# Moving stack transfers, norms and weight preparation between engines in a three-layer transformer kernel, with a new order of steps

## The diff under test

- The first third of the stack's transfers (six a turn) is issued by SyncE instead of ScalarE; SyncE now issues all twelve.
- The pass `(x - mean) * rstd` of the four layer norms is done by VectorE; GpSimd still computes `rstd` by a power, and VectorE waits for it.
- The clears and the preparation of weights, which VectorE did between turns 0 and 1, are spread: VectorE clears rows of two key tiles after `A_norm` of turn 0, and sets ones and scales the weights after `A_v` of turn 0; GpSimd clears `osum`, `x3`, `negs_b`, `x2_old`, a part of `wkv_all` and rows of `qT` after its part of `A_norm`.
- `ORDER` is a new permutation of the same steps.

```diff
 ORDER = steps("""
-    B_vw:0 B_v:0 B_krope B_qn:0 A_norm B_q:0 B_krT B_out B_kn:0 F1_norm B_q:1 B_v:1 B_rank A_t:0 B_w:0 F1_xT
-    A_t:1 B_qn:1 B_vw:1 F1_h:0 B_max1:0 A_t:2 A_t:3 B_kn:1 B_max1:1 A_t:4 B_pos B_q:2 F1_h:1 B_max1:2 B_wn:0
-    B_q:3 B_max1:3 B_sel F1_h:2 B_wn:1 B_max1:4 B_max1:5 B_gate F1_out B_max1:6 B_max1:7 B_ks A_t:5 B_max1:8
-    B_max1:9 A_t:6 B_w:1 A_t:7 A_t:8 B_max1:10 B_max1:11 A_pv:0 A_t:9 A_xT B_m1 B_max3:0 B_soft B_max3:1 A_t:10
-    B_vs B_ksT A_t:11 B_max3:2 B_w:2 B_t1:0 B_max3:3 B_max3:4 B_t1:1 B_t1:2 B_w:3 B_max3:5 B_pv1:0 A_pv:1 B_t1:3
-    B_sm1:0 B_t1:4 B_t1:5 A_o B_max3:6 B_pv1:1 B_max3:7 A_yT B_t1:6 A_out F0_norm B_max3:8 B_t1:7 B_t1:8 B_sm1:1
-    B_max3:9 B_keep B_t1:9 B_pv1:2 B_s2T:0 F0_xT B_sm1:2 B_max3:10 B_s2T:1 B_max3:11 F0_h:0 F0_h:1 B_t1:10
-    F0_h:2 B_t1:11 B_m3 B_s2:0 F0_out B_n2:0 B_norm A_qk B_pv1:3 A_v B_t3:0 B_t3:1 B_t3:2 B_s2:1 B_t3:3 B_sm1:3
-    B_t3:4 B_n2:1 B_pv3:0 B_t3:5 B_sm3:0 B_t3:6 A_max:0 A_max:1 B_pv3:1 A_max:2 B_sm3:1 B_t3:7 A_max:3 A_max:4
-    B_t3:8 A_max:5 A_max:6 B_pv3:2 A_max:7 A_max:8 A_x B_xT B_sm3:2 B_small A_max:9 B_p2:0 B_p2:1 B_t3:9 B_t3:10
-    B_rms B_imp A_max:10 B_pv2:0 B_t3:11 A_max:11 B_nT B_pv2:1 B_pv3:3 A_m B_sm3:3
+    B_krope B_v:0 A_norm B_qn:0 B_q:0 B_qn:1 A_t:0 B_out A_t:1 A_xT F1_norm B_krT B_q:1 A_t:2 B_kn:0 B_rank
+    B_w:0 F1_xT A_t:3 A_t:4 B_vw:0 B_v:1 F1_h:0 A_t:5 B_kn:1 B_max1:0 B_vw:1 B_max1:1 F1_h:1 B_keep B_wn:0 B_q:2
+    B_max1:2 A_t:6 B_pos B_max1:3 B_q:3 F1_h:2 B_sel B_max1:4 B_wn:1 B_max1:5 B_gate F1_out B_max1:6 B_max1:7
+    B_ks A_t:7 A_t:8 B_max1:8 B_max1:9 B_w:1 B_max1:10 B_ksT B_max1:11 B_vs A_pv:0 A_t:9 B_m1 B_max3:0 B_soft
+    B_s2T:0 A_t:10 B_w:2 A_t:11 B_max3:1 B_t1:0 B_s2T:1 B_max3:2 B_w:3 B_t1:1 B_max3:3 A_pv:1 A_v B_max3:4 A_o
+    B_max3:5 B_t1:2 B_t1:3 B_max3:6 B_t1:4 A_yT B_t1:5 A_out B_max3:7 B_pv1:0 B_max3:8 F0_norm B_pv1:1 B_t1:6
+    B_t1:7 B_max3:9 B_max3:10 A_x F0_xT B_sm1:0 B_sm1:1 B_t1:8 B_t1:9 B_s2:0 B_max3:11 F0_h:0 B_n2:0 B_t1:10
+    B_t1:11 B_m3 F0_h:1 A_qk F0_h:2 B_pv1:2 B_t3:0 B_t3:1 B_s2:1 B_sm1:2 F0_out B_t3:2 B_pv1:3 B_t3:3 B_norm
+    B_t3:4 B_pv3:0 B_n2:1 B_sm1:3 B_t3:5 B_sm3:0 B_t3:6 B_pv3:1 A_max:0 A_max:1 B_t3:7 A_max:2 B_sm3:1 B_t3:8
+    A_max:3 A_max:4 B_pv3:2 A_max:5 B_sm3:2 A_max:6 B_xT A_max:7 B_p2:0 B_small A_max:8 B_p2:1 B_rms B_t3:9
+    A_max:9 B_t3:10 B_t3:11 B_imp B_pv2:0 B_nT A_max:10 A_max:11 B_pv2:1 B_pv3:3 A_m B_sm3:3
 """)
...
                 def stack(_):                                    # SyncE
-                    for third, (q_parts, k_parts) in list(enumerate(STACKED))[1:]:
+                    for third, (q_parts, k_parts) in enumerate(STACKED):
                         sp.wait_ge(*at(i, "split", third + 1))
...
                     ins.then_inc(s["act_used"], 1)               # ScalarE, A_qk
-                    act.wait_ge(*at(i, "split", 1))
-                    for stacks, of, parts in ((qTa, 0, STACKED[0][0]), (kTa, 1, STACKED[0][1])):
-                        for part in parts:
-                            act.dma_start(stacks[DA * part:DA * (part + 1), :, :], thirds[:, 0, of, :]).then_inc(s["stacked"], 16)
...
-            def prepare_rest():
+            def clear_rows():                                    # VectorE
-                for rows in (k1T, kwT, qT):
+                for rows in (k1T, kwT):
                     ins = dve.memset(rows[SB:P, :, :], 0.0)
                 ins.then_inc(s["set_dve"], 1)
                 dve.wait_ge(s["set_dve"], 2)
-                dve.memset(wkv_all[0:QL, :, :, :], 0.0)
-                for data in (x3, negs_b, osum, x2_old):
-                    dve.memset(data[:, :, :], 0.0)
-                dve.wait_ge(s["set_pool"], 1)
+
+            def prepare_rest():
+                for keys in (k1T, kwT):
+                    dve.memset(keys[SB:SB + 1, :, :], 1.0)
+                dve.wait_ge(s["set_pool"], 4)
                 dve.wait_ge(s["rest_loaded"], 16 * len(REST))
...
-                for keys in (k1T, kwT):
-                    dve.memset(keys[SB:SB + 1, :, :], 1.0)
                 dve.tensor_scalar(wimp_all[:, :], wimp_all[:, :], wimp[:, 0:1], None, ALU.mult).then_inc(s["set_dve"], 1)
                 dve.wait_ge(s["set_dve"], 3)
+
+            in_first_turn = {"A_norm": clear_rows, "A_v": prepare_rest}
...
-                def norm(name, x):
-                    dve.wait_ge(*at(i, "xn", begun("xn", (name, 0))))
+                def norm(name, x, dst):                          # VectorE
...
                     dve.tensor_scalar(var[:, 0:TB], mv[:, :, 1], LN_EPS, None, ALU.add).then_inc(s["var"], 1)
+                    dve.wait_ge(*at(i, "rstd", done("rstd", name)))
+                    for tb in range(TB):
+                        ins = dve.tensor_scalar(dst[:, tb, :], x[:, tb, :], mv[:, tb, 0:1], rstd[:, tb:tb + 1],
+                                                ALU.subtract, ALU.mult)
+                    ins.then_inc(s["xn"], 1)
...
                 for name, n in walk.order:
                     if name in part_of:
                         part_of[name](n)
+                    if i == 0 and name in in_first_turn:
+                        in_first_turn[name]()
...
+            def clear_rest():                                    # GpSimd
+                for data in (osum, x3, negs_b, x2_old):
+                    ins = pool.memset(data[:, :, :], 0.0)
+                ins.then_inc(s["set_pool"], 1)
+                pool.wait_ge(s["set_pool"], 2)
+                pool.memset(wkv_all[0:QL, :, :, :], 0.0).then_inc(s["set_pool"], 1)
+                pool.wait_ge(s["set_pool"], 3)
+                pool.memset(qT[SB:P, :, :], 0.0).then_inc(s["set_pool"], 1)
+                pool.wait_ge(s["set_pool"], 4)
...
-                def normalise(name, n, x, dst):
-
-                    rsqrt(name, n)
-                    pool.wait_ge(*at(i, "rstd", done("rstd", name)))
-                    for tb in range(TB):
-                        ins = pool.tensor_scalar(dst[:, tb, :], x[:, tb, :], mv[:, tb, 0:1], rstd[:, tb:tb + 1],
-                                                 ALU.subtract, ALU.mult)
-                    ins.then_inc(s["xn"], 1)
```

More of the change, by code:

```diff
@@ L1207, in a_norm @@
                     dve.wait_ge(*at(i, "x_loaded", 16))
-                    norm("A_norm", x0)
+                    norm("A_norm", x0, xn_a)
                 def a_qk(_):
@@ L1230, in f0_norm @@
                 def f0_norm(_):
-                    norm("F0_norm", x1)
+                    norm("F0_norm", x1, xn)
                 def f0_out(_):
@@ L1239, in f1_norm @@
                     dve.wait_ge(*at(i, *emptied("B_out")))
-                    norm("F1_norm", x3)
+                    norm("F1_norm", x3, xn_f)
                 def f1_out(_):
@@ L1254, in b_rms @@
                     dve.wait_ge(*at(i, *emptied("B_small")))
-                    dve.wait_ge(*at(i, "xn", begun("xn", ("B_rms", 0))))
                     for j, (c0, c1) in enumerate(((0, QL), (QL, KR))):
@@ L1331, in turn @@
                     A_out=a_out, F0_norm=f0_norm, F0_h=lambda c: hidden(0, c), F0_out=f0_out,
-                    B_norm=lambda _: norm("B_norm", x2), B_gate=b_gate, B_soft=b_soft, B_rms=b_rms, B_krope=b_krope,
+                    B_norm=lambda _: norm("B_norm", x2, xn_b), B_gate=b_gate, B_soft=b_soft, B_rms=b_rms, B_krope=b_krope,
                     B_q=lambda g: turn_group("B_q", g), B_w=lambda g: turn_group("B_w", g),
@@ L1344, in turn @@
                         part_of[name](n)
+                    if i == 0 and name in in_first_turn:
+                        in_first_turn[name]()
                 walk.chain["dve_step"] = chain[0]
             for i in walk.first():
-                if i == 1:
-                    prepare_rest()
                 turn(i)
@@ L1395, in a_x @@
                         pool.wait_ge(*at(i, *emptied("A_out")))
+                    pool.wait_ge(*at(i, "xn", done("xn", "A_norm")))
                     pool.tensor_tensor(x0_old[:, :, :], x0[:, :, :], bout[:, :].unsqueeze(1).broadcast_to((P, TB, C)), ALU.add)\
@@ L1438, in turn @@
                 part_of = dict(
-                    A_norm=lambda _: normalise("A_norm", TB, x0, xn_a), F0_norm=lambda _: normalise("F0_norm", TB, x1, xn),
-                    B_norm=lambda _: normalise("B_norm", TB, x2, xn_b), F1_norm=lambda _: normalise("F1_norm", TB, x3, xn_f),
+                    A_norm=lambda _: rsqrt("A_norm", TB), F0_norm=lambda _: rsqrt("F0_norm", TB),
+                    B_norm=lambda _: rsqrt("B_norm", TB), F1_norm=lambda _: rsqrt("F1_norm", TB),
                     A_x=a_x, B_n2=b_n2, B_sm1=first_branch, B_sm3=third_branch,
@@ L1447, in turn @@
                         part_of[name](n)
+                    if i == 0 and name == "A_norm":
+                        clear_rest()
                 walk.chain["pool_step"] = chain[0]
```

## The program it belongs to

```python
x = x + attn_a(_layernorm(x), ...)   # "A": 16 heads of 8 channels, causal
x = x + ffn(_layernorm(x), ...)      # "F0": silu(gate) * up, int weights / 127
x = x + attn_b(_layernorm(x), ...)   # "B"
x = x + ffn(_layernorm(x), ...)      # "F1": the same weights as F0

def _layernorm(x, axis=-1, eps=1e-05):
    m = jnp.mean(x, axis=axis, keepdims=True)
    v = jnp.var(x, axis=axis, keepdims=True)
    return (x - m) / jnp.sqrt(v + eps)

def attn_b(x, ...):                  # 16 heads, 32 + 64 rotated channels
    nq = _rms(x @ w_cq, g_qnorm)     # 96 channels
    q = concat(nq @ w_dq_nope, _rope(nq @ w_dq_rope))
    gate = softmax((x @ w_gate).mean(axis=1))
    ckv = _rms(x @ w_ckv, g_kvnorm)  # 32 channels
    k1, v1 = concat(ckv @ w_dk_nope, _rope(x @ w_krope / 16)), ckv @ w_dv
    idx = sort(top_k(x @ w_imp, 32)) # the 32 kept tokens
    ks, vs = rope(x[idx] @ w_selk), x[idx] @ w_selv
    kw, vw = rope(x @ w_wink), x @ w_winv
    a1, a2, a3 = attn(q, k1, v1, causal), attn(q, ks, vs), attn(q, kw, vw, causal)
    return (gate[0] * a1 + gate[1] * a2 + gate[2] * a3) @ w_proj
```

## Baseline

| | |
|---|---|
| median of three executions | 3666.91 us (3644.62 to 3678.22) |
| profiled execution, its own time | 3670.14 us |
| its span in the profile | 3668.3 us |
| TensorE matmul busy | 3409.7 us, 93% |
| VectorE busy | 2535.6 us, 69% |
| ScalarE busy | 1735.4 us, 47% |
| GpSimd busy | 1074.0 us, 29% |
| DMA queues of SyncE / ScalarE, share of 16 DMA engines | 17.2% / 3.1% |
| mean granted TensorE clock | 0.974 of full speed |
| TensorE busy in 0 to 50, 50 to 100, 100 to 150 us | 15.56, 16.91, 29.24 us |
| TensorE and VectorE busy in 300 to 400 us | 96.41 and 74.16 us |
| median duration of one issue of a stack transfer, ScalarE's queue | 0.624 us |

### One profiled run, no edit

How to read it: one execution, slowest core, us unless ns; L and a number is a source line. 1 busy time by engine, 2 the same in 40 slices (tenths; PEclk the granted TensorE clock), 3 DMA queues, 4 the chain that set the end, 5 groups by cost and what they waited for, 6 DMA issues and landing times.

```text
span 3668.3 us, 73529 instructions
## 1 busy us (share of the span) xinstructions
PE 3409.7 (93%) x29098; PEld 2427.9 (66%) x29162; DVE 2535.6 (69%) x5391; ACT 1735.4 (47%) x3366; POOL 1074.0 (29%) x1194
## 2 busy tenths in 40 slices
PE   3799999999999999999999999999999999999998
PEld 1466676666776666676666676666666666766675
DVE  5576777776777776677776677776777766777665
ACT  1344455543555554455553555543545544555453
POOL 0232233332333333233332333332323322333332
PEclk9799999999999999999998999998999999999999
DMA  3221221221212221221221212221212212122210
GB/s 70 40 40 25 47 44 41 45 40 22 46 43 44 45 40 23 46 44 41 45 42 20 46 42 45 42 37 28 46 39 46 40 22 45 42 45 42 38 34 20
DMA packets 190418, 145.86 MB, mean 40 GB/s; under 512 B 21344, under 2 KB 189280, under 8 KB 190080
## 3 DMA queue, kind: packets, MB, share of 16 engines
q1 hardware_dynamic: 159808, 125.71, 17.2%
q10 hardware_dynamic: 30272, 15.46, 3.1%
HBM read 9.51 MB, written 4.19 MB: 4 GB/s over the span
## 4 chain that ended last, share of the span: by engine, by line
PE 72%; DMA 9%; DVE 7%; SPq 3%; POOL 3%; ACT 2%; issue 2%; ACTq 1%; DVEq 0%; POOLq 0%
PE sk L576 18%; PE sq L560 8%; DMA kTa<-thirds 6%; PE sq L563 6%; PE by_dve L592 5%; PE by_act L592 4%; PE by_dve L628 4%; PE sk L579 4%; PE by_act L610 2%; PE by_dve L641 2%; PE by_act L635 2%; PE by_dve L642 2%; SPq L476 2%; DMA qT<-full 2%; PE by_dve L648 2%
## 5 line engine op out<-in xcount | busy, mean ns | idle before, releaser
L934 ACT ACTIVATE probs<-sk 128x512 f32<-128x512 f32 x1152 | 676.6, 597 | 867.6 <-PE sk L579 859.6
L1137 DVE RECIPROCAL rb<-by_dve 128x256 f32<-128x256 f32 x256 | 450.0, 1758 | 300.4 <-PE by_dve L592 300.4
L1116 DVE TENSOR_REDUCE negs_b<-sq 128x2 f32<-128x512 f32 (+1 forms) x768 | 503.1, 679 | 65.9 <-PE sq L563 60.2
L1435 POOL TENSOR_TENSOR full<-full 128x512 f32<-128x512 f32 x256 | 325.0, 1270 | 675.8 <-DVE full L1189 675.8
L576 PE MATMUL sk<-qT,kwT 128*128 128x128 f32 (+1 forms) x2048 | 444.3, 353 | 78.4 <-ACT probs L934 76.2
L576 PEld LDWEIGHTS sk<-qT,kwT 128*128 128x128 f32 x2048 | 327.0, 203 | 138.2 <-ACT probs L934 101.3
L576 PE MATMUL sk<-qT,k1T 128*128 128x128 f32 (+1 forms) x2048 | 400.8, 331 | 3.7 <-DMA qT<-shift_b 3.7
L563 PE MATMUL sq<-mask_q,ident_h 128*128 128x256 bf16 (+1 forms) x1152 | 366.6, 318 | 0.0
L579 PE MATMUL sk<-mask_k,ident_h 128*128 128x256 bf16 (+1 forms) x1152 | 362.1, 314 | 0.0
L1116 DVE TENSOR_REDUCE negs_a<-sq 128x2 f32<-128x512 f32 (+1 forms) x384 | 254.7, 684 | 152.3 <-PE sq L563 151.2
L576 PEld LDWEIGHTS sk<-qT,k1T 128*128 128x128 f32 x2048 | 307.3, 191 | 52.6 <-DMA qT<-shift_b 9.1
(11 more groups left out here) (214 smaller groups left out, 6462.3 us busy)
## 6 DMA issues: line engine op xcount, KB each, us to landing
qT<-full SPq DMA_DIRECT2D x256, 128.0 KB, 3.0
k1T<-shift_b SPq DMA_DIRECT2D x128, 256.0 KB, 5.2
kwT<-full SPq DMA_DIRECT2D x256, 128.0 KB, 3.0
qTa<-thirds ACTq DMA_DIRECT2D x96, 64.0 KB
qTa<-thirds SPq DMA_DIRECT2D x96, 64.0 KB
kTa<-thirds ACTq DMA_DIRECT2D x96, 64.0 KB
kTa<-thirds SPq DMA_DIRECT2D x96, 64.0 KB
x<-L_attn_a_x SPq DMA_DIRECT2D x32, 128.0 KB, 2.1
```

What stands on the lines that cost most here:

```text
L934: act.activation(probs[:, slot_of_probs(use["t"], g), t, :], sk[n % 2][:, :], ACT.Exp, scale=use["scale"]).then_inc(s["probs"], 1)
L1116: dve.tensor_reduce(dst[:, int(m % PIECES > 0), first + hs[0]:first + hs[-1] + 1], sq[n % 2][:, :].rearrange("p (j w) -> p j w", w=w), AX_ ...
L1137: empties(dve.reciprocal(rb[:, n % 2, :], b[:, 0:T]))
L1435: pool.tensor_tensor(products[:, :, 0, :], products[:, :, 0, :], products[:, :, 1, :], ALU.add)\
```

## Expected

The prediction took TensorE, busy 93% of the span, to bound the steady turns. Head -24, keys -28, exponentials -10, normalised tokens -12 and VectorE's stalls +20 us summed to -54 us, 3613 us, between 3560 and 3668.

## On the chip

Faster: a run takes 5.4% less time than it did.

The kernel after the change takes 3462.76 us (median; 3457.54 to 3464.28), before it 3659.81 us in the same comparison (3644.62 to 3678.22). The ratio is 0.9457, with a 95% interval of 0.9409 to 0.9505: 197 us less.

The account below looks back on a forecast made before the run.

Parts of the forecast that it names:

- only idle time can be won: Whole kernel: a change of order can win only TensorE's idle time, 258 us in all, about 90 us in the first 150 us.
- TensorE bounds the steady turns: Steady turns: TensorE is busy 93% of the span, while the other engines have room.
- ScalarE rid of its issues: Steady turns: six issues a turn (3.7 us) leave ScalarE; 10 us of TensorE's 76.2 us wait for exponentials goes.
- The keys: Steady turns: first maxima further behind the projection remove most of the stacked-keys wait outside the head, -28 us.
- The normalised tokens: Layer norms: VectorE needs about half of GpSimd's two 0.89 us passes, shortening the 24.4 us wait, -12 us.
- VectorE standing still for the power: Steady turns: VectorE waits for GpSimd's power four times a turn, about 1.5 us each; some maxima come late, +20 us.
- The rival: Steady turns: busy GpSimd delays the power, VectorE holds up maxima 3 us a turn, 3709 us; slower by over 1%: 0.10.
- The head: Start of kernel: clears and weight preparation move into VectorE's idle time or to GpSimd; 28.16 us wait less 4 us, -24 us.

## Looking back

### Why the change gained 197 us where 47 us were forecast

The forecast was 3613 us from 3667 us, a fall of 54 us (47 us against the 3660 us of the comparison); the kernel took 3463 us, 197 us less. The direction was right, the size wrong, and the steady turns are where it failed: they gave 189 of the 213 us between the two profiled executions, where the forecast had 30 us net for them and 24 us for the head. Two steps failed: that only idle time can be won, and that ridding ScalarE of its issues wins back 10 of the 76 us that TensorE waits for its exponentials.

**The main cause** is the new order, by what it puts between the projection of the first attention's queries and keys and the first step that reads their stacked layout. The twelve transfers that lay them out have all landed 16.4 to 17.6 us after the projection starts, in the medians of the traces of before, after and the old order with all issues on SyncE. The old order gave TensorE 13.1 us of work for that time, the new one 17.2 us, and in the kernel after the last landing, at 16.4 us in the median and 17.5 us at the latest, falls inside it but for two waits of 0.3 us at most. With this one projection moved back by six steps in the finished kernel, and nothing else, the kernel took 3699.8 instead of 3462.8 us: 237 us, more than the whole gain. TensorE then waited 172.6 us for the keys, in all 32 turns, and its busy time rose from 3328.3 to 3423.8 us. That is only 17 us less than the 3716.9 us of the old order with all issues on SyncE, which has the same short distance: without the distance, the rest of the change brought little. From the other side, lengthening the work in that old order from 13.1 to 16.5 us brought it from 3716.9 to 3592.7 us, although the edit made a new wait of 73 us. The new order alone, without the other parts, brought the kernel from 3661.9 to 3551.9 us.

**Where the rest lies.** Taking the six issues a turn off ScalarE gave 54 us more (3517.0 us with them put back, 3462.8 us without). The norms and the spread preparation together gave the remaining 35 us (3551.9 to 3517.0 us, both in the new order with ScalarE issuing). Of these, 17.8 us are seen in the head, where the first store moved from 275.9 to 258.1 us. The norms alone, in the old order, made no clear difference (ratio 0.9964, 0.9924 to 1.0004). The preparation was not run by itself, and the two were not separated in the new order.

Point by point:

- *TensorE bounds the steady turns, and only its idle time can be won.* The first half holds: 96% busy after. The second half is the step that failed worst. Of the 212.9 us between the profiled spans, 131.5 us are idle time and 81.4 us are busy time, with the same 29098 matmuls. Busy time isn't fixed work: right behind a gap of 2.52 us the granted clock went to its lower level, 1.2 instead of 2.4 GHz, for 3.4 us, and each such stretch cost half its length. There were 29 stretches at the lower level behind the first 230 us before, and three after. The slices of the page of before hardly show this, and the forecast had no term for the clock, though its mean of 0.974 was known: (1 - 0.974) x 3668 = 95 us, against 21 us after. A stall in every turn had to be priced at its own length and, beside that, at what the clock lost behind it: 2.5 + 1.7 = 4.2 us, in about 30 turns 126 us.

- *ScalarE rid of its issues: 10 of the 76 us that TensorE waits for its exponentials.* Mis-sized. All of it was one wait in each turn (76.2 us, 30 times, 3.3 us at most), and the timeline shows it behind the 3.95 us in which ScalarE issued transfers. Count and longest of that row said already that it was one place and one reason. With the issues on SyncE and nothing else changed, the wait went to nothing. But the time went up, to 3716.9 us from 3661.9 us: TensorE reached the first maxima earlier, while the keys landed at much the same time, and it waited 132.3 us for them instead of 51.7 us, 3.6 us in each steady turn in the mean, in one with a gap of 4.83 us with the clock low for 6.7 us behind it. The profiled execution of that kernel, the fastest of ten, was no slower than before; the others ran at mean clocks of 0.946 to 0.963, and which waits they had stays open. The term can't be had alone: taking the issues off ScalarE lost 55 us in the old order and gained 54 us in the new. In the new one, issues left on ScalarE delayed a tanh and with it the output of the first feed-forward, 55.5 us in 32 turns. The Trainium skill (Perfetto Trace Analysis, DMA Optimizations) says that balancing transfers over the engines that can issue them may help where the generation of descriptors is the bottleneck. The traces here do not show that case: in the old order a second issuer ended the last issue 1.4 us earlier (8.35 instead of 9.75 us after the start of the projection), but the last landing was at 17.6 us with two issuers and at 16.7 us with one.

- *The keys: most of the 38.8 us of wait behind the first turn go, -28 us.* The mechanism was right (the first maxima stand further behind the projection), and by that row the number was nearly right too: 38.8 us fell to 8.8 us. But 15.7 us of it stood in the second turn, and the first turn's wait rose from 12.9 to 23.8 us, so the whole row fell by 19 us only; and in the steady turns, 22 us before and next to nothing after, the row says little: it was small before only because the stall for the exponentials, earlier in the same stretch, gave the transfers 2.5 us more to land. The two waits stood in a row behind one event, and removing the first lengthens the second. What decides is work against latency: 13.1 us against a last landing at 17.6 us before, 17.2 us against 16.4 us after (medians). That the number came near is luck.

- *The normalised tokens: -12 us.* The wait went from 24.4 to 3.0 us, 21 us, so the row was mis-sized by 9 us. Little of it reached the time, as the next step now waits for ScalarE's copies of the keys (`k1T`), 20.4 us. In the new order with GpSimd normalising, the two waits were 12.4 and 6.1 us.

- *VectorE standing still for the power: +20 us.* Not found. VectorE waits 0.8 us in each norm, 106 us over the span, and is busy 56 us longer, but with the norms alone the kernel didn't slow down. It was 75% busy after the change, and none of TensorE's four largest steady waits is for the maxima's banks. VectorE had less room than the forecast took: 105 us a turn with 72 us of work is the span divided by 35, while a steady turn took 109.3 us and, at 74.16 us busy in 100, held some 81 us of it. The rival, in which VectorE holds up the maxima for 3 us in each turn (3709 us), didn't happen either.

- *The head: -24 us.* The first store did come 24.1 us earlier, but by luck and not by the sum that was given. TensorE began turn 1 at 60.48 instead of 75.35 us, 14.9 us earlier. The forecast placed the preparation of weights behind the split of the keys, while the stack is in flight; in the new order the step that projects the values, behind which the preparation stands, is ahead of the projection of queries and keys, so VectorE did all of it before the split, which came at 35.7 instead of 21.9 us, and the first maxima at 44.31 instead of 33.98 us. The rest of the 24 us came from the turns that fill the pipeline.

**What stays open:** how the clock chooses its level. In the profiled executions gaps of 1.5 to 1.8 us in each turn left it full in nearly all turns (two kernels), gaps of about 2.2 us gave a mean clock of 0.985, gaps of about 2.5 us one of 0.974 to 0.981, and mean gaps of 3.6 and 4.5 us one of 0.970 and 0.961; no run varied the gap by itself. The order's other moves were not tried one by one, and the norms and the preparation were not taken apart in the new order.

### What to carry to other kernels

Where a transfer chain stands between two steps of the bounding engine, compare the latency of the chain with the work that the order puts between the two steps, not with the wait that the profile shows, as an earlier stall in that stretch hides a part of it; here one step at the wrong place undid all that the whole change had gained. A wait that occurs once in every turn, with the same releaser, is one cause and can go as a whole, and its price is the gap and the half-speed matmuls behind it, so multiply (1 - mean clock) by the span before calling busy time fixed. Taking work off an engine paid here only in the order in which the next wait had room; try the two together.

### What the runs showed of the hardware

- The granted clock reacted here to gaps that are short against a slice of the page. Behind a gap of 2.52 us four matmuls of 128x256 took 2.07 us, where the same four took 1.13 us elsewhere in the turn, and the clock was low for 3.4 us; behind 4.83 us it was low for 6.7 us. With gaps of 1.5 to 1.8 us in each turn the mean clock stayed at 0.992 and 0.993.
- With SyncE issuing all twelve transfers of 64 KB within the on-chip memory, the last of them landed 7.0 us after the end of the last issue in the median of the old order (2.9 to 8.1 us) and 6.6 us in that of the new (2.6 to 7.7 us), although a single transfer of 128 KB from `full` lands in 3.0 us in the median. With ScalarE issuing six of them in the old order it was 9.2 us, though the last issue ended 1.4 us earlier.
- ScalarE did no compute while it issued transfers: it stood idle for 3.4 us over six issues of 0.62 to 0.68 us each.
